# A two-layer decoder on one core: first loads, middle and end rewritten, two operations moved in the second half

## The diff under test

The first loads are put in another order and split over semaphores (`consts_loaded`, `head_loaded`, `loaded`, `loaded_late`), and VectorE's set-up goes behind the first keys. The last cross attention gets a function of its own, `last_cross`, which uses the three wide PSUM banks in turn and handles its tail by tiles; the maximum over the partitions is taken by a matmul with ones. The weight's mean and its quantisation move into the first half's early passes. `x2` and its statistics are written straight into the stored state. The last experts get a function of their own, `finish`, with three banks and a store by tile. In the second half's loop ScalarE's order changes, and one reduction of VectorE moves.

```diff
# SyncE: loads
-            for dst, src in (consts, consts16, be, mask_t, weights_a tail, weights_ab, q0 and k0): ... loaded
-            sp.dma_start(wts[:, 2 * INNER:WIDE], ...).then_inc(loaded_late.sem, 16)
+            sp.dma_start(x_in[:, :, :], x_v[0]).then_inc(x_loaded.sem, 16)
+            sp.dma_start(cst[:, :], consts).then_inc(consts_loaded.sem, 16)
+            sp.dma_start(wts[:, 0:HEAD_A], weights_a[:, 0:HEAD_A]).then_inc(head_loaded.sem, 16)
+            for dst, src in (consts16, weights_a tail, mask_t, weights_ab, be): ... loaded
+            sp.dma_start(wts[:, HEAD_A:WIDE_A], weights_a[:, HEAD_A:WIDE_A]).then_inc(loaded_late.sem, 16)
...
-            sp.wait_ge(peak_done.sem, G + peak_done.lead)
+            sp.wait_ge(ox_made.sem, ox_made.at(G - 1, 3))
+            sp.wait_ge(x1b_ready.sem, x1b_ready.at(G - 1, 1))
             sp.dma_start(wts[:, WIDE:BN], weights_b[:, WIDE:BN]).then_inc(loaded.sem, 16)
# TensorE: the last cross attention, banks pb, pc, pa, pb for its four tiles
-            pass_a(None, None, G - 1)
+                scores_x(0)
+                scores_x(1)
+                scores_x(2)
+                turn_x(0)
+                turn_x(1)
+                scores_x(3)
+                attend_x(0)
+                turn_x(2)
+                attend_x(1)
+                attend_x(2)
+                turn_x(3)
+                turn_zx(0)
+                turn_zx(1)
+                project_x(0)
+                attend_x(3)
+                project_x(1)
+                turn_zx(2)
+                project_x(2)
+                pe.wait_ge(xn_ready.sem, xn_ready.at(0, 1))
+                turn(pe_, nrm, xn_turned)
+                pe.wait_ge(peak_local.sem, 1)
+                pe.matmul(pd[:, 0:P], ones[:, :], fold[:, D:2 * D], ...).then_inc(peak_all.sem, 1)
# GpSimd
+            pass_a(1, 0, None)
+            pool.wait_ge(weight_sum.sem, 1)
+            pool.partition_all_reduce(ffs[:, 2:3], ffs[:, 0:1], P, ReduceOp.add)
...
-            pool.partition_all_reduce(ffs[:, 1:2], ffs[:, 3:4], P, ReduceOp.max)
-            pool.partition_all_reduce(ffs[:, 2:3], ffs[:, 0:1], P, ReduceOp.add).then_inc(peak_all.sem, 1)
# VectorE: end of pass_a (x is the older group)
                 if a is not None:
                     keep_vx()
+                if b is None:
+                    sum_x1(a)
+                    norm_apply(a, x1, res, mv, rstd, rstd1, x1_ready)
                 if x is not None:
-                    norm_apply(x, x2, resx, mvx, rstdx, rstd2, x2_ready)
+                    norm_apply(x, x2(x), resx, mvx, rstdx, rstd2, x2_ready)
# VectorE: the weight
                 pass_a(g + 1, g, g - 1)
+                if g == 2:
+                    quantise_weight()
# ScalarE, pass_b: second half
                 for c in range(2):
                     for p in range(NP + 1):
+                        if m is not None and c == 0 and p == 5:
+                            query_square(m, 3)
                         if m is not None and p < NP:
                             keep_k(c, p)
...
+                        if f is not None and c == 0 and p == 0:
+                            root(f, x5_stat, lnv, mv, rstd, x5_rstd)
                         if m is not None and c == 0:
+                            if p == 0:
+                                query_square(m, 1)
                             if p == 1:
-                                query_square(m, 1)
                                 keep_q(0)
                                 query_root(m, 1)
...
-                            if p == 5:
-                                query_square(m, 3)
...
-                if m is not None:
-                    root(m, x5_stat, lnv, mv, rstd, x5_rstd)      # was the pass's last line
# VectorE, pass_b: second half
+                if f is not None:
+                    norm_apply(f, x5, resx, mv, rstd, x5_rstd, x5_ready)
                 if m is not None:
                     query_sum(m, 1)
...
                     scale_q(m, 2)
+                    query_sum(m, 3)
                 if n is not None:
                     quantise()
                 if m is not None:
-                    query_sum(m, 3)
                     keep_q(2)
                     scale_q(m, 3)
...
-                if m is not None:
-                    norm_apply(m, x5, resx, mv, rstd, x5_rstd, x5_ready)      # was the pass's last line
# TensorE: the last experts, banks pb, pc, pa, pb for the four tiles (a tile's eight experts fill one)
-            pass_b(G - 1, None, None)
+                experts(0)
+                experts(1)
+                pe.wait_ge(cw_ready.sem, cw_ready.at(f, 1))
+                ... turn cw
+                experts(2)
+                pe.wait_ge(cwt_ready.sem, cwt_ready.at(f, 1))
+                ... bias product into pe_, be_made
+                experts(3)
# VectorE: the last experts
+                mix(0)
+                dve.wait_ge(be_made.sem, be_made.at(f, 1))
+                own(dve.tensor_tensor(flat(resx), pe_[:, :], flat(x5), ALU.add))
+                own(dve.tensor_tensor(y[:, 0, :], y[:, 0, :], resx[:, 0, :], ALU.add))
+                stat(0)
+                for t in range(1, TILES):
+                    mix(t)
+                    stat(t)
+                    apply(t - 1)
+                apply(TILES - 1)
```

More of the change, by code:

```diff
@@ L412, in queries_keys @@
                         pe.wait_ge(nt_ready.sem, nt_ready.at(a, 1))
+                    if p == 0 and a == 0:
+                        pe.wait_ge(head_loaded.sem, 16)
                     if p >= 2:
@@ L422, in values @@
                 def values(t):
+                    if t == 0 and a == 0:
+                        pe.wait_ge(loaded_late.sem, 16)
+                        pe.wait_ge(loaded.sem, LOADED_A)
                     if t == 0:
@@ L574, in _, with last_cross, scores_x, turn_x @@
             pass_a(None, G - 1, G - 2)
-            pass_a(None, None, G - 1)
-            pe.wait_ge(loaded.sem, LOADED_B)
-            pe.wait_ge(ones_set.sem, 1)
+            def last_cross(x):
+                scored = (pb, pc, pa, pb)
+                parts = (((0, 1), pc), ((2,), pa), ((3,), pb))
+                def scores_x(t):
+                    if t == 0:
+                        pe.wait_ge(qx_kept.sem, qx_kept.at(x, 1))
+                        pe.wait_ge(kx_kept.sem, kx_kept.at(x, 1))
+                        pe.wait_ge(vx_masked.sem, vx_masked.at(x, 1))
+                    if t == 1:
+                        pe.wait_ge(s_shifted.sem, s_shifted.at(x, TILES))
+                    if t == 2:
+                        pe.wait_ge(z_kept.sem, z_kept.at(x, TILES))
+                    if t == 3:
+                        pe.wait_ge(px_kept.sem, px_kept.at(x, 1))
+                    for j in range(2):
+                        for rows in range(2):
+                            r = slice(64 * rows, 64 * rows + 64)
+                            col = 512 * rows + 256 * j
+                            for b in range(2):
+                                at = t * P + b * S
+                                last = pe.matmul(scored[t][S * b:S * b + S, col:col + 256], qg[r, j, at:at + S],
+                                                 kj[x % 2][r, :, at:at + S], start=True, stop=True)
+                    last.then_inc(sx_made.sem, 1)
+                def turn_x(t):
+                    src = (stx[:, :], st[:, 0, :], st[:, 1, :], stx[:, :])[t]
+                    pe.wait_ge(sx_exp.sem, sx_exp.at(x, t + 1))
+                    for i in range(NP):
+                        last = pe.transpose(scored[t][:, P * i:P * i + P], src[:, P * i:P * i + P], ident)
+                    last.then_inc(px_turned.sem, 1)
+                def attend_x(t):
+                    if t == 0:
+                        pe.wait_ge(vx_ready.sem, vx_ready.at(x, 1))
+                    if t >= 2:
+                        pe.wait_ge(zx_ready.sem, zx_ready.at(x, t - 1))
+                    pe.wait_ge(px_kept.sem, px_kept.at(x, t + 1))
+                    for i in range(NP):
+                        for b in range(2):
+                            last = pe.matmul((pe_, pd)[t % 2][S * b:S * b + S, 18 * i:18 * i + 18],
+                                             pt[t % 2][:, i, S * b:S * b + S], vblk[:, 2 * t + b, i, :],
+                                             start=True, stop=True)
+                    last.then_inc(zx_made.sem, 1)
+                def turn_zx(part):
+                    tiles, bank = parts[part]
+                    pe.wait_ge(zx_ready.sem, zx_ready.at(x, tiles[-1] + 1))
+                    pe.wait_ge(px_kept.sem, px_kept.at(x, part + 2))
+                    for t in tiles:
+                        last = pe.transpose(bank[:, t * P:(t + 1) * P], zx[:, t, :], ident)
+                    last.then_inc(zx_turned.sem, 1)
+                def project_x(part):
+                    tiles, bank = parts[part]
+                    pe.wait_ge(zxt_ready.sem, zxt_ready.at(x, part + 1))
```

(127 more changed lines are left out.)

318 lines of the change are left out of this document (245 added, 73 removed).

## The program it belongs to

```python
# layer 0: self attention with 16 heads of 64, cross attention with 16 heads of 8, quantised FFN
x1 = LN(x  + attn(rms_normed(x)))
x2 = LN(x1 + cross(x1, ctx))
xn = LN(x2) * ln_gamma + ln_beta                       # eps 1e-3
beta, gamma = mean(abs(weight)), max(abs(xn))          # gamma: over ALL tokens
w_q = clip(round(weight / (beta + 1e-5)), -1, 1)
x3 = LN(x2 + clip(xn * 128 / gamma) @ w_q * (gamma * beta / 128))
# layer 1: basis attention, cross attention with normed queries and keys, top-2 of 8 experts
x4 = LN(x3 + basis_attention(x3))
x5 = LN(x4 + perceiver(LN(ctx), LN(x4)))               # 16 heads of 64, rmsnorm(q), rmsnorm(k)
g  = top2_softmax(x5 @ Wg.T)
x6 = LN(x5 + sum_e g[e] * (x5 @ We[e].T + be[e]))
```

## Where the time went without the edit

| what | value |
|---|---|
| time, median of 3 | 2748.67 us (2747.16 to 2750.54) |
| profiled execution: its time, its span | 2748.22 us, 2746.2 us |
| busy: PE, PEld, DVE, ACT, POOL | 90%, 58%, 66%, 49%, 21% |
| chain that ended last: PE, DVE, ACT, issue | 70%, 18%, 8%, 2% |
| mean granted TensorE clock, share of full | 0.961 |
| PE busy in 0 to 30 us | 10.67 us, clock 1.00 |
| PE busy in 980 to 1060 us | 27.55 us, clock 0.50 |
| PE busy in 2700 to 2746 us | 21.56 us, clock 0.50 |
| a load of x, issue to landing, median of 16 | 2.8 us |
| cross attention's shift of one tile in the last pass | 1.24 us (L1443) and 1.24 us (L1444) |
| last pass: first expert product to last mixing | 2709.73 to 2739.69 us |

### One profiled run, no edit

The page is one execution under the profiler, slowest core; times in us unless marked ns, Lnnn a source line. Parts: engine busy times, 40 slices in busy tenths (PEclk is TensorE's granted clock), DMA queues, the critical chain, the costliest instruction groups (busy, mean ns, idle before and its releaser), DMA issues.

```text
span 2746.2 us, 74596 instructions
## 1 busy us (share of the span) xinstructions
PE 2465.3 (90%) x32624; PEld 1584.4 (58%) x32624; DVE 1824.9 (66%) x4229; ACT 1346.4 (49%) x2339; POOL 586.4 (21%) x583
## 2 busy tenths in 40 slices
PE   6999999999999943899999999999999999999995
PEld 3666666666666632565565565555655655656643
DVE  4777888787888732566666666666666666666654
ACT  3455555555555521555554555545555555455451
POOL 1232222333233322122122022112112112112110
PEclk9999999999999955999999999999999999999996
DMA  2000000000000000000000000000000000000000
GB/s 70 11 11 13 10 10 10 14 10 13 10 10 10 6 31 20 5 2 9 2 10 9 2 9 9 2 9 9 10 2 9 10 1 9 9 1 9 6 2 8
DMA packets 29220, 28.23 MB, mean 10 GB/s; under 512 B 1241, under 2 KB 26081, under 8 KB 28513
## 3 DMA queue, kind: packets, MB, share of 16 engines
q1 hardware_dynamic: 28896, 23.47, 2.8%
HBM read 19.27 MB, written 4.19 MB: 9 GB/s over the span
## 4 chain that ended last, share of the span: by engine, by line
PE 70%; DVE 18%; ACT 8%; issue 2%; POOL 1%; DMA 0%; SPq 0%; DVEq 0%; ACTq 0%; POOLq 0%
PE pa L720 5%; PE pd L479 4%; PE pb L753 4%; PE pa L415 4%; PE pa L772 4%; PE pc L419 4%; PE pe L813 4%; PE pc L693 4%; PE pc L740 3%; PE pc L673 3%; PE pb L505 2%; PE pd L764 2%; PE pa L430 2%; PE pc L451 2%; PE pa L673 2%
## 5 line engine op out<-in xcount | busy, mean ns | idle before, releaser
L1344 POOL TENSOR_TENSOR sq<-kt 128x512 f32<-128x512 f32 x128 | 133.4, 1042 | 719.2 <-ACT kt L1098 527.7
L720 PE MATMUL pa<-wts,vblk 128*128 128x512 f32 x512 | 245.8, 602 | 0.0
L1264 POOL TENSOR_TENSOR va<-va,small 128x1024 f32<-128x1024 f32 x64 | 121.8, 1904 | 561.8 <-DVE small L1427 561.8
L1681 DVE SCALAR_TENSOR_TENSOR y<-pe,small,y 128x128 f32<-128x128 f32 x448 | 157.1, 351 | 81.9 <-PE pe L813 68.3
L1626 DVE TENSOR_TENSOR st<-pc,small 128x1024 f32<-128x1024 f32 x128 | 155.8, 1217 | 83.7 <-PE pc L740 69.1
L1119 ACT ACTIVATE st<-st,small 128x1024 f32<-128x1024 f32 x128 | 146.8, 1147 | 117.8 <-DVE st L1626 117.8
L740 PEld LDWEIGHTS pc<-qt,kt 64*64 64x64 f32 x8192 | 131.1, 134 | 73.0 <-issue 46.5
L813 PE MATMUL pe<-wts,tx 128*128 128x512 f32 x256 | 149.2, 666 | 24.7 <-ACT kq L1056 12.2
L753 PE MATMUL pb<-va,st 128*64 128x65 f32 x4096 | 151.6, 225 | 11.9 <-DVE sq L1637 11.5
L720 PEld LDWEIGHTS pa<-wts,vblk 128*128 128x128 f32 x512 | 91.7, 190 | 118.8 <-issue 103.3
L1113 ACT ACTIVATE va<-pa 128x1024 f32<-128x1024 f32 x128 | 130.0, 1016 | 58.7 <-PE pa L720 58.5
(11 more groups left out here) (233 smaller groups left out, 5418.0 us busy)
## 6 DMA issues: line engine op xcount, KB each, us to landing
x_in<-x SPq DMA_DIRECT2D x16, 256.0 KB, 2.8
c_in<-ctx_t SPq DMA_DIRECT2D x16, 256.0 KB, 2.7
c_in<-ctx SPq DMA_DIRECT2D x16, 256.0 KB, 3.1
out<-zx SPq DMA_DIRECT2D x16, 256.0 KB, 2.4
wts<-weights_a SPq DMA_DIRECT2D x2, 1024.0 KB, 9.3
wts<-weights_b SPq DMA_DIRECT2D x1, 2048.0 KB
wts<-weights_a SPq DMA_DIRECT2D x1, 969.0 KB
wts<-weights_b SPq DMA_DIRECT2D x1, 807.5 KB
```

The costliest lines, as they stand in the source:

```text
L720: last = pe.matmul(pa[:, 512 * h:512 * h + 512], kvt[:, b, :], w("yv", 512 * h, 512 * h + 512), start=True, stop=True)
L1681: last = dve.scalar_tensor_tensor(y[:, t, :], made, weight, y[:, t, :], ALU.mult, ALU.add)
```

## On the chip

New time over old: 0.9651, so faster.

The changed kernel takes 2650.14 us (median of 4 runs, 2649.41 to 2655.46) against 2748.36 us: a ratio of 0.9651, 95% interval 0.9638 to 0.9663, or 98.2 us less. The forecast was 2644 us, 8 in 10 between 2616 and 2672. Three of the four runs lie at 2649.4 to 2650.3 us and the profiled one is the longest, 2655.46 us with a span of 2653.7, so its parts add to 92.5 us and not to 98.2.

The account below looks back on a forecast made before the run. TensorE was taken to bound the two loops, with one dependency chain setting the time at start, middle and end. Savings of 10 + 50 + 33 + 12 = 105 us gave 2644 us, 8 in 10 between 2616 and 2672.

Parts of the forecast that it names:

- The start: Start of the kernel: the first x tile, loaded first, brings the first queries about 10 us forward.
- The middle: Last group's first scores to its quantisation, with the token sum ahead: three banks and a matmul maximum save 50 us.
- The last step, the maximum itself: Middle: the peak's reduction, done by a matmul, takes 2 us.
- From first scores to the peak: Middle: 28 us, as three banks let VectorE's shifts overlap TensorE and ScalarE.
- The token sum put ahead of the older norm: Middle: this reordering adds 3 us to the 47 us saved there.
- The second half: Second half's 15 passes: TensorE waits less for two queries' squares, 2.2 us a pass, 33 us; least certain, 0 to 50.
- 1.3 us a pass from the second query: Second half: its squares no longer start behind the key copies; VectorE's token norm stays in between, so 1.3 us.
- 0.9 from the fourth: Second half: 0.9 of the 3.07 us between its product and squares is saved each pass, as quantising stays in the way.
- The slower outcome: Second half: ScalarE's new order holds key copies back 8 us in each of 15 passes; about 2760 us, slower 0.02.
- The end: End of the kernel: with three banks products and mixing overlap, saving 12 us of 30.
- The bias product: End: it queues behind two of the products, within the 12 us saving.

## Review

### Why the prediction was right, and where its steps missed

The time fell by 98 us. In the profiled execution nearly all of it lies in three places: 40 us between the last cross attention's scores and the first quantisation, 31 us in the steps of the second half's loop, 20 us at the end. In the second half the cause is the order on ScalarE and VectorE: put back alone, it costs 32.6 us. For the other two places the traces alone show it: the last cross attention on three banks by tiles, with the normalisation and the weight taken ahead, and at the end expert products that overlap the mixing. The forecast, 105 us, came near partly by luck: 13 us too much at the start and 9 in the middle were partly made good by 8 too little at the end, and the second half's sum was reached with the wrong terms.

**The start: the gain came and was given back.** Forecast: 10 us, since the first tile's load no longer waits behind eight others. Measured: the first queries start 10.5 us sooner (9.95 against 20.42 us), but the context values of the first half's last pass start 3.0 us later. The step that failed is the unspoken one, that the passes in between stay as they were. They went from 59.30 to 59.91 us, because GpSimd, rid of three copies, now begins an addition while VectorE norms x1, and the norm takes 2.1 us in place of 1.2. With the copies put back into a spare buffer the passes were 59.30 us again and the kernel took 2645.7 us in place of 2650.1. Another pass was 4.4 us longer, as the weight's quantisation, seven short instructions of VectorE, stood ahead of that norm. With the copies back and the quantisation moved to where VectorE is idle, the kernel took 2638.2 us and the first half was 10.3 us ahead of the old kernel: the start's gain in full.

The Trainium skill, "SBUF — State Buffer", section "Who interferes with whom", says that a `tensor_scalar` between SBUF tensors can run in a mode that takes a port pair shared with GpSimd, and that the loser is blocked for the whole of the other's instruction. By that rule the norm waits out the addition. The trace agrees: the addition runs from 614.71 to 615.99 us, and the norm's last instruction from 614.79 to 616.07, 1.29 us in place of 0.39 in the old kernel. The rule would have GpSimd's `tensor_scalar` do the same, and there the measurement decides: in the old kernel the norm runs beside one and takes 1.22 us.

**The middle: 50 us forecast, 41 measured in the profiled execution and 45 in other traces.** The mechanism was right: three banks, tiles handled one by one, normalisation ahead, the maximum by a matmul. The last step, the maximum itself, was sized well (2 us forecast, 2.2 from 1013.86 to 1016.06). Two terms were too large. From first scores to the peak 28 us were forecast, and the profiled execution shows 35.3 (978.54 to 1013.86): TensorE, not VectorE, bound the middle of it with pieces of 1.8 to 1.9 us at a clock of 0.64 (978 to 1002 us; the scores of a tile take 1.92 us there and 0.94 in the loop at the full clock), and GpSimd's normalisation of the first tiles held the end for 5 us. In five traces of kernels with the same middle the clock there is 0.78 to 0.81, TensorE's pieces behind the last scores take 1.0 to 1.2 us, and the same stretch takes 31.2 us, still 3 more than forecast.

The token sum put ahead of the older norm was to give 3 us and gave 0.9: TensorE had turned the tokens at 972.64 us, but ScalarE computed the older norm's second root (from 974.18) before it copied them (974.29). By the chains of the old kernel and of those five, the stretch ahead of the peak went from 54.9 to 31.2 us, and the one behind it from 22.8 to 2.2. GpSimd's reduction was the smaller part: with it put back alone the kernel took 2655.2 us, 5 us more, of which the traces show 3.7 at this place. How banks, tiles and the early normalisation share the rest was not measured apart.

The Trainium skill, "GPSIMD Engine Reference", section "Instruction dispatch", gives about 6 us for the first call of a freshly loaded GpSimd routine, with no instruction to be seen. The trace with the reduction put back agrees: GpSimd is idle for 5.82 us before a reduction of 0.38. In the old kernel it was idle for longer, 8.18 us, and there the measurement decides.

**The second half: the right sum from the wrong terms.** Forecast: 1.3 us a pass from the second query and 0.9 from the fourth, 33 us in all. Measured: with the old order put back the kernel took 2682.8 us, 32.6 more. But passes with the granted clock at 1.00 throughout differ by only 0.9 us: 99.2 us now, 99.8 with the second query put back alone, 99.5 with the fourth, 100.06 with both. That makes 12 us in fourteen steady steps. The largest part is TensorE's clock. With both put back, nine of the fourteen are 1.7 us longer still (9 x 1.7 = 15 us), and in each of the nine the clock is granted at 0.66 over the 5 us behind the second query's stall. The old kernel has nine such steps too. In the new order none is left, and none with the fourth query alone put back, but there are eight with the second alone: the falls come with the second query's old place. The rest of the 32.6 us lies in the passes at the two ends of the loop, about 2 us each.

The forecast had no term for the clock in this half, though the granted clock's mean over the old kernel's passes is 0.99 and not 1.00. Both terms on the path were too large. VectorE's token norm, 2.1 us beside GpSimd's additions before and after, now ends behind the second query's squares, so TensorE's wait fell from 2.20 to 1.60 us only. The wait for the fourth query's scaling, 1.60 us, became a wait of 1.28 for the quantised tokens. The slower outcome that the forecast allowed for, key copies held back by 8 us a pass, did not come: every pass got shorter. Whether the second query's squares or the token norm's root, which moved with them, keep the clock up was not measured apart.

**The end: 12 us forecast, 20 measured.** The mechanism, products overlapping the mixing, was right in the trace; no run put it back. The bias product queues behind three tiles' products, not two. From the end of the gates' product to the end of the kernel there were 44.2 us and are 24.6. The mis-sized term is most likely the products. At the old kernel's rows (4.18 us for a tile's products, 1.03 for turning the gate weights, 2.09 for the bias product) the bias would arrive 15.7 us after the gates, an estimate that fits the 12 us. In the new kernel the first tile's products take 3.61 us, the next 2.17 and the third 1.72, and the bias is there after 9.0 us. TensorE no longer alternates with VectorE, and the clock rises: 0.91 over 2632 to 2640 us, with TensorE busy throughout, against 0.50 in the old kernel's 31 us of products, where it was busy for 16.6.

The 5 us by which the profiled execution is longer than the median lie ahead of the second half. In the traces of three kernels that are the same up to there, the last context values start 1.1 to 1.7 us sooner and the middle is 4.1 us shorter. What stays open is why the clock in the middle falls lower in one execution than in another.

### What to carry to other kernels

A time won ahead of a steady loop counts only if the loop's passes stay as long as they were: compare one pass before and after, to a hundredth of a microsecond. Work taken off an idle engine is not free of effects, as it moves what that engine does next, here into an instruction of VectorE that it slows. When a stall of a few microseconds is taken out of a TensorE-bound loop, look at the clock behind it, since that can be worth more than the stall (here 15 us of 33, against 12 for the waits). Compare a stage in every trace that has the same code there, since its clock can differ from one execution to the next (the middle took 37.5 us in one and 33.4 in five).

### What the runs showed of the hardware that was not expected

GpSimd's `tensor_tensor` (128x512 f32 in SBUF) held up VectorE's `tensor_scalar` between SBUF tensors (four of 128x128 in 2.08 us against 1.22), but GpSimd's own `tensor_scalar` beside the same instructions did not: in the kernel before, VectorE's 1.22 us lie wholly within its 3.17.

After a reduction over the partitions, GpSimd's next `tensor_scalar` waited nearly as long as the reduction itself had: in the kernel before, 7.24 us ahead of the reduction and 6.91 ahead of the `tensor_scalar`, both in the chain that ended last.

The same stall of TensorE, 3.0 us busy of 5, was followed by a fall of the clock in one pass (granted 0.66 over the next 5 us) and by none in another (1.00). Such a fall cost 1.7 us a pass with the old order, and over many passes it comes out as a mean. The runs do not show why one pass has it and the next has not.
